# Attention's contraction rows in another order: query and key loads with 16 or 32 outermost in place of two

**Profile.** The page is one execution under the profiler, slowest core; times in us unless marked ns, Lnnn a source line. Parts: engine busy times, 40 slices in busy tenths (PEclk is TensorE's granted clock), DMA queues, the critical chain, the costliest instruction groups (busy, mean ns, idle before and its releaser), DMA issues. The chain is left out here.

```text
span 2222.3 us, 33888 instructions; the slowest of 8 cores (2206.6 to 2222.3 us)
## 1 busy us (share of the span) xinstructions
PE 1941.3 (87%) x12162; PEld 1208.0 (54%) x12162; DVE 1523.1 (69%) x3184; ACT 1024.0 (46%) x1537; POOL 800.6 (36%) x985
## 2 busy tenths in 40 slices
PE   5899879999999999996839999999879999547878
PEld 5788732233323333333629888888767777412256
DVE  5787788999999999991835444454457776546543
ACT  3344536787777777775712222122132221116720
POOL 4357874333221121200443334234354452155310
PEclk9999978999999999998959999999969999758989
DMA  4024642222211211103640201100030000343110
GB/s 128 1 63 114 185 136 82 84 61 82 74 40 53 62 36 57 38 23 112 207 144 1 91 22 31 35 22 29 13 102 24 20 14 12 91 125 106 52 40 10
DMA packets 117965, 145.73 MB, mean 66 GB/s; under 512 B 23720, under 2 KB 92584, under 8 KB 117162
## 3 DMA queue, kind: packets, MB, share of 16 engines
q1 hardware_dynamic: 93558, 105.99, 15.7%
q0 software_dynamic: 23168, 36.53, 5.6%
q10 hardware_dynamic: 1076, 1.06, 0.2%
HBM read 94.15 MB, written 49.03 MB: 64 GB/s over the span
## 5 line engine op out<-in xcount | busy, mean ns | idle before, releaser
L1378 ACT ACTIVATE f_fa_probs<-f_fa_score 128x1024 f32<-128x1024 f32 x576 | 562.1, 1023 | 208.2 <-PE f_fa_score L1526 205.5
L1423 DVE TENSOR_REDUCE f_ready_pm<-f_fa_ring 128x1 f32<-128x512 f32 x980 | 611.2, 683 | 22.7 <-PE f_fa_ring L1499 18.3
L1541 PE MATMUL f_fa_acc<-f_fa_probs,f_fa_va 128*32 128x512 f32 (+1 forms) x2112 | 256.2, 557 | 2.2 <-ACT f_fa_probs L1378 1.1
L1526 PE MATMUL f_fa_score<-f_fa_qs,f_fa_ks 64*128 64x512 bf16 (+1 forms) x1408 | 196.7, 382 | 17.2 <-issue 10.5
L1499 PE MATMUL f_fa_ring<-f_fa_ks,f_fa_qs 64*128 64x512 bf16 x704 | 178.6, 397 | 28.5 <-DMA f_fa_qs<-ffn_qk 17.6
L1499 PEld LDWEIGHTS f_fa_ring<-f_fa_ks,f_fa_qs 64*128 64x128 bf16 x704 | 50.7, 93 | 218.8 <-DVE f_ready_pm L1423 127.8
L1280 POOL CAST f_fa_pair<-f_fa_mx 128x16 bf16<-128x16 f32 (+1 forms) x38 | 7.4, 194 | 375.8 <-DVE f_fa_mx L1431 375.8
L2117 POOL TENSOR_TENSOR fe_hl<-fe_v,fe_hh 128x384 fp32r<-128x384 f32 x88 | 88.9, 1017 | 101.9 <-ACT fe_hh L2172 101.7
L1526 PE MATMUL f_fa_score<-f_ready_qs,f_ready_ks 64*128 64x512 bf16 (+1 forms) x896 | 123.6, 387 | 0.3 <-ACT f_fa_probs L1378 0.2
L2215 DVE SCALAR_TENSOR_TENSOR fe_acc<-fe_ex,fe_row,fe_acc 128x256 f32<-128x256 f32 x132 | 63.9, 484 | 84.1 <-PE fe_ex L2304 81.1
L1526 PEld LDWEIGHTS f_fa_score<-f_fa_qs,f_fa_ks 64*128 64x128 bf16 (+1 forms) x1408 | 69.9, 95 | 79.6 <-issue 23.7
(11 more groups left out here) (483 smaller groups left out, 4742.1 us busy)
## 6 DMA issues: line engine op xcount, KB each, us to landing
ffn_qk<-fr_parts SPq DMA_DIRECT2D x96, 128.0 KB, 2.7
f_fa_raw<-w POOLq DMA_DIRECT2D x20, 512.0 KB, 4.1
fe_row<-sorted_rows SPq DMA_DIRECT2D x10, 780.0 KB, 4.3
f_fa_ks<-ffn_qk SPq DMA_DIRECT2D x52, 128.0 KB
f_fa_qs<-ffn_qk SPq DMA_DIRECT2D x72, 64.0 KB
fr_x<-x SPq DMA_DIRECT2D x8, 512.0 KB, 7.1
after_linear<-fr_x SPq DMA_DIRECT2D x8, 512.0 KB, 4.1
ffn_src<-fr_src SPq DMA_DIRECT2D x8, 512.0 KB, 4.4
```

The source lines that it names most:

```text
L1378: nc.scalar.activation(probs[n % 4][:, :, :], score[n % 2][:, :, :], ACT.Exp, scale=SCALE).then_inc(exp_done, 1)
L1423: nc.vector.tensor_reduce(pm[:, j % 2, j // 4, j // 2 % 2:j // 2 % 2 + 1], bank(x)[:, :], AX.X, ALU.max).then_inc(ring_read, 1)
L1526: mm = nc.tensor.matmul(score[n % 2][:, h], ks[u % NB][rows, part, k * P:(k + 1) * P], qs[u % NB][rows, part, queries], start=part == 0, s ...
L1541: mm = nc.tensor.matmul(acc[32 * s:32 * s + 32, :], va[u % NB][:, k, h, :], probs[n % 4][:, h, at:at + HQ], start=k == 0, stop=k == KT - 1)
```

**Old kernel.**

- time, median of 3 (range): 2225.59 us (2224.07 to 2232.48)
- profiled execution, its own time: 2224.22 us
- its span, slowest core (all cores): 2222.3 us (2206.6 to 2222.3)
- TensorE busy: 1941.3 us, 87%
- VectorE busy: 1523.1 us, 69%
- ScalarE busy: 1024.0 us, 46%
- GpSimd busy: 800.6 us, 36%
- granted TensorE clock, mean of the slowest core: 0.932
- DMA queue of SyncE (q1): 93558 packets, 105.99 MB, 15.7% of 16 engines
- DMA queue of GpSimd (q0): 23168 packets, 36.53 MB, 5.6%
- loads of query rows issued by GpSimd: 64 KB each, median 2.5 us from issue to landing
- TensorE idle before unit 2's maxima pass, first attention phase (348.7 us): 4.5 us

**Task.**

```python
q = (src @ Wq).reshape(Bb, Tt, H, DH).transpose(0, 2, 1, 3)
k = (src @ Wk_c @ Wk).reshape(Bb, Tt, H, DH).transpose(0, 2, 1, 3)
v = (src @ Wv_c @ Wv).reshape(Bb, Tt, H, DH).transpose(0, 2, 1, 3)
q = _apply_rope(q, sin, cos)
k = _apply_rope(k, sin, cos)
attn = jnp.einsum('bhqd,bhkd->bhqk', q, k) / np.sqrt(DH)
attn = jax.nn.softmax(attn, axis=-1)
sa = jnp.einsum('bhqk,bhkd->bhqd', attn, v)
...
x = x + _L0_attn_a_ref(_layernorm(x), ...)
x = x + _L0_ffn_ref(_layernorm(x), ...)
x = x + _L0_attn_b_ref(_layernorm(x), ...)
x = x + _L0_ffn_ref(_layernorm(x), ...)
```

**Patch.** The contraction rows of a head get another order, the same in queries and keys, so that each sum has the same terms. Before, the main key rows were the 32 rows of high and middle parts written twice, one copy behind the other (outermost 2), and each half of the query rows was one part written twice (outermost 2). After, each key row stands twice in a row (outermost 32, then 2), and each half of the query rows goes dimension by dimension with its high and middle parts side by side (outermost 16, then 2). The rest rows are interleaved in the same way: the query load has 16 outermost in place of 2, and the two key loads write every second partition. The number of transfers and their bytes stay as they are; the names for the counts (6 and 6) replace the literals.

```diff
--- before.py
+++ after.py
@@ -129,23 +129,27 @@
             "va": sb("ready_va", [P, T // P, 2, 32]), "pm": sb("ready_pm", [P, 2, T // P, 2])}
 
 
+MAIN_LOADS, REST_LOADS = 6, 6
+
+
 def main_rows(q, k, qk_d, u, query_tokens):
+
+    for h in range(2):
+        of_q, of_k = qk_d[0, 2 * u + h, 0:2, :, 0:query_tokens], qk_d[1, 2 * u + h, 0:2]
+        yield (k[ROWS[h]:ROWS[h] + 4 * DH, 0],
+               of_k.rearrange("b d t -> (b d) t").rearrange("r (o t) -> r o t", o=1).broadcast_to([2 * DH, 2, T]))
+        for part in range(2):
+            at = ROWS[h] + 2 * DH * part
+            yield q[at:at + 2 * DH, 0], of_q.rearrange("p d t -> d p t")
+
+
+def rest_rows(q, k, qk_d, u, query_tokens):
 
     for h in range(2):
         of_q, of_k = qk_d[0, 2 * u + h, :, :, 0:query_tokens], qk_d[1, 2 * u + h]
-        yield k[ROWS[h]:ROWS[h] + 64, 0], of_k[0:2].rearrange("(o b) d t -> o (b d) t", o=1).broadcast_to([2, 2 * DH, T])
-        for part in range(2):
-            yield (q[ROWS[h] + 32 * part:ROWS[h] + 32 * part + 32, 0],
-                   of_q[part:part + 1].broadcast_to([2, DH, query_tokens]))
-
-
-def rest_rows(q, k, qk_d, u, query_tokens):
-
-    for h in range(2):
-        of_q, of_k = qk_d[0, 2 * u + h, :, :, 0:query_tokens], qk_d[1, 2 * u + h]
-        yield q[ROWS[h]:ROWS[h] + 32, 1], of_q[0:3:2]
+        yield q[ROWS[h]:ROWS[h] + 2 * DH, 1], of_q[0:3:2].rearrange("p d t -> d p t")
         for r, part in enumerate((2, 0)):
-            yield k[ROWS[h] + r * DH:ROWS[h] + (r + 1) * DH, 1], of_k[part]
+            yield k[ROWS[h] + r:ROWS[h] + 2 * DH:2, 1], of_k[part]
 
 
 def maxima_rows(q, neg, QT):
@@ -178,7 +182,7 @@
     pairs = [(g, kind) for g in range(NG) for kind in range(2)]
 
     QT, SIDES, AHEAD = T // P, 4 * (T // P), 12
-    FETCH, FETCHES = 33, 20
+    FETCH, FETCHES = 33, 2 * MAIN_LOADS + REST_LOADS + 2
     SIDES_FROM, SIDES_IN = 46, (3, 3, 3, 3, 4, 4, 4, 4, 4, 4, 4, 4)
     assert sum(SIDES_IN) == SIDES + AHEAD and sum(SIDES_IN[:9]) == SIDES
 
@@ -367,7 +371,12 @@
                         sp.wait_ge(s, PER * 96)
                     sp.wait_ge(val_out, PER * 16)
                     sp.wait_ge(ready_set, 2)
-                n, m = divmod(i, 6)
+                m, n = i, 0
+                for count in (MAIN_LOADS, REST_LOADS, MAIN_LOADS):
+                    if m >= count:
+                        m, n = m - count, n + 1
+                    else:
+                        break
                 if n < 3:
                     at = n // 2
                     rows = rest_rows if n == 1 else main_rows
@@ -380,7 +389,7 @@
             go({"project": lambda t: store_group(t // K4) if t % K4 == K4 - 1 else None, "norm2": store_source,
                 "rotate": lambda m: store_parts(m, ((0, hi_ready),)),
                 "split": lambda m: store_parts(m, ((1, mid_ready), (2, lo_ready))), "values": store_values, "fetch": fetch})
-            sp.wait_ge(rest_in, 6 * 16)
+            sp.wait_ge(rest_in, REST_LOADS * 16)
             sp.wait_ge(va_in, 2 * 16)
             sp.wait_ge(side_rows, 2 * 16)
             sp.wait_ge(src_out, NG * 16)
@@ -813,7 +822,7 @@
                 u, n = divmod(j, SIDES)
                 p, half, h, x = n // 4, n // 2 % 2, n % 2, ("side", j)
                 if n == 0:
-                    pe.wait_ge(side_in[u], 6 * 16)
+                    pe.wait_ge(side_in[u], MAIN_LOADS * 16)
                 free(x)
                 rows = slice(ROWS[h], ROWS[h] + 4 * DH)
                 nc.tensor.matmul(bank(x)[:, :], ready["qs"][u][rows, 0, p * P:(p + 1) * P],
@@ -1493,7 +1502,7 @@
 
                         pe.wait_ge(rows_set[u], 2)
                     if mains(u):
-                        pe.wait_ge(loaded[u % NB], mains(u) * 6 * 16)
+                        pe.wait_ge(loaded[u % NB], mains(u) * MAIN_LOADS * 16)
                 free(x)
                 rows = slice(ROWS[h], ROWS[h] + 4 * DH)
                 nc.tensor.matmul(bank(x)[:, :], qs[u % NB][rows, 0, p * P:(p + 1) * P], ks[u % NB][rows, 0, half * G:(half + 1) * G],
@@ -1515,7 +1524,7 @@
                 if k == 0 and n % NQ == 0:
 
                     if rests(u):
-                        pe.wait_ge(rest_in[u % NB], rests(u) * 6 * 16)
+                        pe.wait_ge(rest_in[u % NB], rests(u) * REST_LOADS * 16)
                         pe.wait_ge(rows_in[u % NB], rests(u) * 32)
                 if n >= 2:
```

**Estimate beforehand.** Waits where units are used as rows land, with two-outermost transfers keeping two of sixteen DMA engines busy, were taken as the limit. 6 + 6 + 5 + 3 = 20 us, less 1: 2225.6 - 19 = 2207 us, between 2196 and 2220.

**Outcome.** Run time went down by 1.2%.

The changed kernel takes 2201.87 us (median of 5, 2200.5 to 2202.61) beside 2226.24 us for the kernel before (median of 5, 2224.07 to 2232.48): a ratio of 0.988 with a 95% interval of 0.9865 to 0.9894, 24.4 us less. The spans of the cores are 2189.8 to 2199.0 us. TensorE's busy time is what it was (median of the cores 1934.1 us before, 1933.6 us after), so the gain is idle time.

A forecast was written before the change was run, and what follows sets the result against it.

The forecast's parts named there:

- The first wait of the second attention phase: TensorE's 17.6 us before unit 0's first product in the second attention phase; about 6 us were to go.
- The maxima rows of unit 0: TensorE's 6.7 us before its first score matmul in the second attention phase; nearly all to go, counted as 6 us.
- The score matmuls of unit 1: 7.5 us before unit 1's first score matmul, second attention phase; about 5 to go, maxima rows no longer queuing behind unit loads.
- The first attention phase: Nothing to win from 400 to 600 us; a 4.5 us idle before unit 2 was to lose some 3 us.
- Contention: 1 us taken off the expected gain for contention with the values and the weight pieces.
- The other side: Spread loads queue before maxima rows and weight pieces, waits only move, SyncE's descriptor work grows: about 2230 us; slower 0.04.
- the sum of 20 us: Expected gain over both attention phases before contention: 6 + 6 + 5 + 3 = 20 us.

**Why the prediction was right, and where a step of it missed.**

**Main cause.** The gain is 24.4 us (2226.24 to 2201.87 us), and about 21 us of it come from SyncE's loads of the main query and key rows, which no longer share two DMA engines. In the kernel before, with loads queued, the DMA engines were busy 0.13 of a 5 us window at 49 GB/s, and 0.13 is two of sixteen; two packets were under way for 84% of that window, and never fewer. With the main rows alone changed the kernel took 2206.6 us beside 2227.4 us. With queries and keys both back at two outermost, in the new row order, it took 2220.8 us, with the window of 0.13 at 49 GB/s and a wait of 17.7 us for the first loads again. With the old row order and every transfer cut in two so that it had 16 or 32 outermost it took 2207.6 us, in spite of 20 transfers for a unit in place of 12. The number of outermost is what counts, not the order of the rows, and not the size of the transfers, which is the same before and after the change. In the run with both at two outermost the main key rows held the low part for the middle one (the rest rows the reverse), which changes no size, and the keys of a head came in two transfers for one.

The Trainium skill, DMA: Bandwidth & Descriptors, section Why a DMA increments its semaphore by 16 and not by 1, says that a transfer is spread over the largest number of engines, up to 16, that divides the slowest dimension (the outermost that is not 1) of both access patterns, and that on SyncE's queue these are the lowest-numbered ones. The share of 0.13 with several loads queued agrees with both halves of this: two engines, and the same two for all.

**The first wait of the second attention phase.** The prediction took 6 us off the 17.6 us that TensorE stood before unit 0, as its last load had been issued 8.8 us before the start. The wait fell to 11.1 us, 6.5 us less; from the end of the last issue (1956.1 us) to the first product (1958.2 us) it is now 2.1 us. Right in mechanism and size.

**The maxima rows of unit 0.** TensorE stood 6.7 us before its first score matmul, for the two rows of maxima. Predicted: about 6 us less, because they no longer stand behind unit loads. The wait is gone: the first score matmul follows the last maxima product at once, and the stretch from the first product to the first score shrank from 24.0 to 16.4 us, 7.6 us less. Right, and a little too small: the wait before the transpose of unit 0's maxima fell too, from 3.4 to 2.2 us. Most of the old delay lay behind the issue. The maxima were ready at 1983.8 us and SyncE held them back for 1.9 us; then the scores began 7.5 us after the issue had ended (1987.1 to 1994.5 us), in the changed kernel 2.6 us after it (1971.6 to 1974.3 us).

**The score matmuls of unit 1.** Here a step missed. The prediction took 5 of the 7.5 us before the first score matmul of unit 1 and named the maxima rows' place in the queue as the only limit. In the kernel before they did come late, though SyncE issued them at once: their issue ended at 2006.1 us and the scores began 9.1 us later.

```profile
2004.81 1.31 SPq L1239 DMA_DIRECT2D f_fa_qs<-f_fa_neg  x2
```

```profile
2015.22 1.04 PE L1526 MATMUL f_fa_score<-f_fa_qs,f_fa_ks 64*128 64x512 bf16 x4 [7.45 <-issue]
```

The wait of 7.5 us went, but one of 6.4 us came at the transpose of unit 1's maxima. There TensorE waits for GpSimd, which splits them only after four rounds of copying values, setting rows and issuing loads, 27.4 us after its first copy. The stretch from the first score to the last product still shrank by 5.5 us (109.8 to 104.3). A later wait of 2.6 us before a score matmul is gone too, and with the 1.1 us by which the two large waits differ it makes 3.7. The other 1.8 us are busy time: TensorE was busy for 96.3 us of this stretch before and 94.6 us after (medians of the cores). Its granted clock was at the lower level, 1.2 GHz, for 21.3 us of it before and 15.6 us after, but that this is the reason is not shown: with queries and keys both back at two outermost it was low for 16.6 us, with 96.0 us busy. So the sum came out near the right size by another way than the one given.

**The limit behind it.** With GpSimd's chain as the next limit, gains and losses at the start no longer add. With the queries alone at two outermost the first wait was 13.0 us, with the keys alone 15.5 us, and yet the kernels took 2201.7 and 2202.8 us, as much as the changed one: with the keys alone the wait for GpSimd was 1.8 us in place of 6.4. TensorE's wait for GpSimd goes with the length of GpSimd's chain from the first copy of values to the splitting of unit 1's maxima. In the changed kernel the chain takes 27.4 us and the wait is 6.4 us; with the main rows alone changed, where a rest query load takes longer to issue, they are 28.4 us (1966.99 to 1995.34) and 7.8 us; with the old row order and eight rest loads for a unit 30.9 us (1963.52 to 1994.42) and 10.2 us. With both at two outermost TensorE no longer waits for this chain: the wait for unit 0's maxima rows is 6.3 us (2.3 us with the keys alone), as they are issued only at 1980.6 us behind two loads that held the queue for 5.71 us and are used another 7.2 us after their issue, and the time goes up by 19 us.

**The first attention phase.** Predicted: 3 of an idle time of 4.5 us before unit 2. That idle is gone on every core, and the phase is 3.4 us shorter by the median of the cores. Right in size, and partly by luck: the 4.5 us stood on the slowest core alone, the others had 1.6 to 2.6 us there, so by the median this wait gave about 2 of the 3.4 us, and the rest was not traced. The phase's long middle didn't move, as said: TensorE was busy 197.41 us from 400 to 600 us, beside 197.61 before.

**Contention and the rest rows.** One microsecond was taken off for contention with the values and the weight pieces, and the opposite happened to the values. SyncE issues them behind unit 0's loads; GpSimd's wait for them fell from 9.3 to 4.6 us, and its first copy came 6.6 us after their issue in place of 11.6 us. With queries and keys both back at two outermost the wait was 9.5 us again. So the chain that became the next limit also starts earlier. The prediction gave nothing to the rest rows that GpSimd loads; with them alone changed the kernel took 2222.6 us beside 2228.8 us (ratio 0.997, 0.9955 to 0.9984), of which the attention phases show 2.7 us. On top of the main rows they shorten GpSimd's chain by 1.0 us, TensorE's wait for it by 1.4 us and the stretch behind the first score matmul by 1.4 us (105.7 to 104.3 us), as GpSimd's issue of a query load fell from 635 to 527 ns. What else they bring is not traced to a wait.

**The other side.** By the prediction's strongest way to a loss the spread loads were to delay the maxima rows and the weight pieces, and issuing was to take longer, for 2230 us. It did not come so. SyncE's issue of a pair of query loads is 1.20 us with the queue free, as it was before (1.21 us), and in the second attention phase TensorE waits neither for the maxima rows nor for a weight piece.

The predicted 2207 us were 5 us too many. By the stretches the first wait gave 7.1 us for 6, the maxima rows of unit 0 7.6 for 6, what lies behind the first score 5.5 for 5 and the first phase 3.4 for 3, together 3.6 us more than the sum of 20 us, some of it from the rest rows that the sum lacked; and the microsecond for contention was not lost.

**What to carry to other kernels.**

Look at what stands outermost in a transfer: here a leading copy or part dimension of two left fourteen DMA engines idle, and a DMA share of 0.13 in a window where loads are queued was the sign of it. Reordering rows that are only summed over cost nothing, and cutting each such transfer in two gave 19.8 us, most of the same. It pays where data are used as they land, at the start of a phase; before counting the waits one by one, look for the chain that comes next, as here GpSimd's, because it swallowed part of the gain and made half of the repair worth as much as the whole.

**What was not expected of the hardware.**

- The parts don't add: in the changed kernel, the main queries alone put back at two outermost cost nothing measurable (2201.7 us), the main keys alone neither (2202.8 us), both together 18.9 us (2220.8 us beside 2201.9).
- SyncE is held when many loads on two engines are queued: a pair of query loads took 1.21 us to issue at first and 7.09 us behind other loads. The small, urgent maxima rows suffer twice: for unit 0 SyncE held them back for 1.9 us, and then they were used 7.5 us after their issue in place of 2.6 us.
- GpSimd's rest query load took 635 ns to issue with two outermost and 527 ns with 16, for the same 32 rows.
